# Signed attention of a fused graph network: rows of the selection matmuls split over the two halves of the array, two heads side by side

## Chip, cores and metric

One core of a Trainium2 chip runs the whole program in one launch. The metric is the device time of that launch in microseconds. Engines are called by the names of the profile: PE is TensorE's matmul path, PEld its weight loads, DVE is VectorE, ACT is ScalarE, POOL is GpSimd, SP issues the transfers.

## What is computed

Four graph layers with a residual each, over 3327 nodes with 128 features. The change lies in the third one (`L2`), whose attention has three heads. Cut to that:

```python
for i in range(HEADS):                       # 3 heads
    hW = h @ W[i]
    e_plus  = leaky_relu(concat(hp, hm) @ a[i])   # one score per node j
    e_minus = leaky_relu(concat(hm, hp) @ a[i])
    att = where(edge_adj > 0, e_plus[None, :], -9e15)
    att = where(edge_adj < 0, e_minus[None, :], att)
    att = softmax(att, axis=1)
    support += att * edge_adj @ hW
```

## The kernel before

The scores depend on the column j alone, so a row of the softmax needs only the largest score among its neighbours as its shift. The kernel does not compute that shift exactly. It cuts the range of scores of each head into 14 intervals (`WINDOWS`), keeps exp(score - upper edge) of each node for each interval, and lets each row of the matrix choose its interval. Each such number is split into 3 bf16 parts, so there are 3 parts x 3 heads x 14 intervals = 126 rows (`ROWS`), in the order part, head, interval.

The stages of layer 2, each a block of its own behind a barrier of all engines:

- `signed_sums` (L815 to L912): for each of 26 tiles of nodes and each half of the columns, 4 bf16 matmuls with 18 weight columns and 4 f32 matmuls with 128. An f32 matmul is two MATMUL instructions in the trace, which go over the moving columns twice each.
- `windows_of` (L915 to L987): DVE makes the exponents, ACT the exponentials, and DVE splits them into three bf16 parts (`split_bf16`, L426 to L431: copy, subtract, copy, subtract, copy over 1092 elements), for each of two signs.
- `turn_windows` turns `U3` [nodes, rows] into `UT` [rows, nodes].
- `choose_windows` (L1026 to L1142): streams the adjacency matrix in two halves of the columns. At the end of each half `finish` runs, in 4 units of 416 columns: PE spreads the choices onto the rows with the table `diffs`, once for all heads and once for each head (4 matmuls), and ACT copies each from PSUM; the copies for a head go to `chosen[:, h, :]`.
- `signed_attention` (L1145 to L1273): for each bank of output columns (six of 512 and one of 256) and each tile j of 128 source nodes, and each head h:
  - **select**(j, h), L1249: one bf16 matmul over all 126 rows, `UT` of tile j with `chosen` of head h. Since `chosen[:, h]` is zero in the rows of the other heads, the result is the weight of head h for 128 nodes by 512 columns. It goes to PSUM bank Q + h.
  - **weigh**(j, h), L1206: DVE multiplies it with the positive part of the adjacency tile into `sa_wa`.
  - **multiply**(j, h), L1269: one f32 matmul (two instructions) of `sa_wa` with `h`, added up in PSUM bank ACC + h over all j.

The order on PE is written out by hand: for each j, for each head: select(j + 1, h), multiply(j, h). Select(j + 1, h) waits for weigh(j, h), which empties its bank. At j = 3, 5, 7 a denominator matmul (L1261) comes ahead of that, and at j = 4, 6, 8 DVE does a clip and a reciprocal (L1212, L1215) after the third weigh. After a bank, DVE scales the three sums (L1222), and `project` (L1239) uses them at j = 1 of the next bank. The adjacency matrix has no negative entries here, so the pass `s = 1` isn't run.

Of the kernel before, what the change touches and what calls it, by code (L numbers as in the profile page):

```python
# [5 lines left out]
BF16 = mybir.dt.bfloat16  # L6
# [36 lines left out]
UNITS = 4  # L43
# [6 lines left out]
PAIRED = 32 + SCORES  # L50

# [154 lines left out]
def late_weights(k, c, until_layer3):  # L206

    nc, d = k.nc, k.d
    rows = dict(ln_g=P, ln_b=P)
    kept = dict(l3w1T=(P, D_ATTN), l3w2T=(P, P), l3w3T=(P, D_ATTN), u1T=(P, STEPS * P), u2T=(P, STEPS * P), ln_g=(P, P),  # L210
                ln_b=(P, P))
    passing = dict(paired=(PAIRED, 2 * L2_HEADS), steps=(P, 2 * WINDOWS),
                   diffs=(L2_HEADS * WINDOWS, (L2_HEADS + 1) * ROWS), head_rows=(ROWS, L2_HEADS * P),
                   gat_w=(P, L2_HEADS * P), gat_wT=(P, L2_HEADS * P), gat_a=(P, 2 * L2_HEADS), ewihT=(P, 3 * P),
                   ewhhT=(P, 3 * P), nwihT=(P, 3 * P), nwhhT=(P, 3 * P),
                   **{n: (P, 3) for n in ("ebih", "ebhh", "nbih", "nbhh")})
    c.update((n, k.sb(n + "_sb", list(s))) for n, s in kept.items())
    c.update((n, k.sb(n + "_sb", list(s), ctx=until_layer3)) for n, s in passing.items())
    shapes = {**passing, **kept}
    with ExitStack() as ctx:  # L220
        arrived = k.sem("late_weights", ctx)
        block = ctx.enter_context(nc.Block())

        @block.sync
        def _(sp):
            for n in shapes:
                source = d[n].to_broadcast([P, rows[n]]) if n in rows else d[n]
                sp.dma_start(c[n][:], source).then_inc(arrived, 16)
            sp.wait_ge(arrived, 16 * len(shapes))
# [685 lines left out]
def windows_of(k, c, sp, U3, ind):  # L915
# [4 lines left out]
    with ctx:  # L920
# [30 lines left out]
        def _(dve):  # L951
# [33 lines left out]
            for s in (0, 1):  # L985
                dve.wait_ge(exped, s + 1)
                split_bf16(link, nc, [U3[:, s, :, n, :] for n in range(3)], u[:, s, :, :])  # L987


def turn_windows(k, U3, ident_bf, UT):  # L990

    nc, ctx = k.nc, ExitStack()
    with ctx:
# [3 lines left out]
        @block.tensor  # L997
        def _(pe):
            for s in (0, 1):
                for b, c, w in BANKS:  # L1000
                    if s and b % 2 == 0:
                        pe.wait_ge(taken_dve, b // 2 + 1)
                    elif s:
                        pe.wait_ge(taken_act, b // 2 + 1)
                    for t in range(c // P, (c + w) // P):
                        last = nc.tensor.matmul(k.psf[0:ROWS, t * P:(t + 1) * P],
                                                U3[:, s, t, :, :].rearrange("p s c -> p (s c)"), ident_bf[:, :],
                                                start=True, stop=True)
                    last.then_inc(turned, 1)
# [16 lines left out]
def choose_windows(k, not_ident, U3, ind, diffs, chosen, mass):  # L1026
# [3 lines left out]
    HK = H * WINDOWS  # L1030
    with ctx:
# [77 lines left out]
        def _(pe):  # L1109
            def add_up(ic, j, n, signed):  # L1110
                if j == 0 and ic:
                    pe.wait_ge(taken, ic * UNITS * (H + 1))
                    pe.wait_ge(weighed, ic * UNITS)
                pe.wait_ge(ready, n + 1)
                for s, mat in enumerate((pos, neg) if signed else (pos,)):
# [4 lines left out]
                    for u in range(UNITS):  # L1120
                        at = slice(u * UNIT, (u + 1) * UNIT)
                        last = nc.tensor.matmul(k.ps[0:ROWS, 4 + u, 0:UNIT],
                                                U3[:, s, j, :, :].rearrange("p s c -> p (s c)"), mat[:, n % 2, at],
# [3 lines left out]
            def finish(ic):  # L1127
                for u in range(UNITS):
                    pe.wait_ge(compared, ic * UNITS + UNITS)
                    for h in range(H + 1):  # L1130
                        n = (ic * UNITS + u) * (H + 1) + h
                        if u:
                            pe.wait_ge(taken, n - H)
# [11 lines left out]
def signed_attention(k, c, not_ident, UT, chosen, mass, esT):  # L1145
# [4 lines left out]
    with ctx:  # L1150
# [81 lines left out]
        def _(pe):  # L1232
# [10 lines left out]
            for ic, col, w in BANKS:  # L1243
                def add_up(s, m):
                    def select(j, h):
                        n = ic * T + j
                        if n >= 1:
                            pe.wait_ge(m.weighed, (n - 1) * H + h + 1)
                        nc.tensor.matmul(k.ps[:, Q + h, 0:w], UT[:, s, j * P:(j + 1) * P], chosen[:, h, col:col + w],  # L1249
                                         start=True, stop=True).then_inc(m.selected, 1)  # L1250
                    for h in range(H):
                        select(0, h)
                    for j in range(T):
# [9 lines left out]
                        for h in range(H):  # L1263
                            if j + 1 < T:
                                select(j + 1, h)
                            pe.wait_ge(m.weighed, n * H + h + 1)
                            if s == 0 and j == 0 and ic:
                                pe.wait_ge(drained, (ic - 1) * H + h + 1)
                            nc.tensor.matmul(k.ps[:, ACC + h, 0:w], k.h[:, j, :], wa[:, n % 2, h, 0:w],  # L1269
                                             start=s == 0 and j == 0, stop=False, skip_group_check=True  # L1270
                                             ).then_inc(m.added, 1)
# [128 lines left out]
def layer2(k, c):  # L1400
# [3 lines left out]
    with ExitStack() as ctx:  # L1404
# [3 lines left out]
        with ExitStack() as inner:  # L1408
            UT = k.sb("l2_UT", [ROWS, 2, NP], BF16, ctx=inner)
            chosen = k.sb("l2_chosen", [ROWS, H, NP], BF16, ctx=inner)  # L1410
            mass = k.sb("l2_mass", [ROWS, NP], ctx=inner)
            with ExitStack() as until_chosen:
                U3 = k.sb("l2_U3", [P, 2, T, 3, HK], BF16, ctx=until_chosen)
                ind = k.sb("l2_ind", [P, 2, T, HK], BF16, ctx=until_chosen)
                ident_bf = k.sb("l2_ident", [P, P], BF16, ctx=until_chosen)
                diffs = k.sb("l2_diffs", [HK, (H + 1) * ROWS], BF16, ctx=until_chosen)
# [661 lines left out]
def window_tables(np):  # L2078
# [9 lines left out]
    diffs = np.zeros((H * K, (H + 1) * ROWS), np.float32)  # L2088
# [56 lines left out]
```

## Time and profile before

| | us |
|---|---|
| median of three runs | 3522.57 (3520.54 to 3524.56) |
| the profiled execution | 3520.06 |
| its span, first to last instruction | 3518.2 |

| engine | busy us | share of the span | instructions |
|---|---|---|---|
| PE | 2778.3 | 79% | 22076 |
| DVE | 2543.6 | 72% | 6099 |
| ACT | 1540.6 | 44% | 1692 |

The page gives busy time over the whole span, a mean over four layers with different limits. The change touches only a part of layer 2, so what counts is that part: its start and end in the trace (signed attention runs from 1198.97 to about 1822 us), the share of each engine there, and at the level of single instructions the distance from one start to the next. A matmul's recorded duration runs past the start of the next one, because matmuls are pipelined; the cost of a matmul in a stream is the distance between starts, not its duration.

### The profile page before, as it was taken

Reading aid. Unit: us, or ns where it says so; the run is one execution under the profiler, and the core shown is the slowest. Engines: PE = TensorE matmul, PEld = TensorE weight load, DVE = VectorE, ACT = ScalarE, POOL = GpSimd, SP = SyncE. Lnnn points to the kernel's source line nnn. Section 1 sums busy time; section 2 is a strip of 40 time slices with the busy share of each in tenths; the row PEclk is TensorE's granted clock in tenths of the full one; section 3 lists DMA queues with packets and bytes.
Section 4 is the critical chain, followed back from the end, with each engine's and each line's share of the span. In section 5 each row is a group of like instructions: output and inputs, shape, how many; then the busy total and the mean of one; then the engine's idle time right before and its main releaser. Section 6 shows DMA issues by size and latency. Waiting matters only on the chain. (4 is left out here: it accounts for less than half of the span.)

```text
span 3518.2 us, 59431 instructions
## 1 busy us (share of the span) xinstructions
PE 2778.3 (79%) x22076; PEld 1933.2 (55%) x22076; DVE 2543.6 (72%) x6099; ACT 1540.6 (44%) x1692; POOL 99.0 (3%) x166
## 2 busy tenths in 40 slices
PE   5767999948977899999997458888786578778773
PEld 2335999944433344444453246676675466666673
DVE  6566999962245666777764578988886688989885
ACT  3326999930001000000002266666662667777761
POOL 0000000000000000000000000000000001001000
PEclk9987999978988999999998788998988789999986
DMA  9951433325638522222210022111210212112110
GB/s 381 426 224 32 120 110 102 106 59 185 214 107 321 223 72 75 73 72 75 68 36 0 22 77 79 60 67 71 79 59 1 78 59 79 59 59 79 59 40 20
DMA packets 79509, 363.12 MB, mean 103 GB/s; under 512 B 13688, under 2 KB 19104, under 8 KB 65696
## 3 DMA queue, kind: packets, MB, share of 16 engines
q1 hardware_dynamic: 78016, 358.18, 29.0%
q8 instruction: 117, 1.92, 0.2%
q10 hardware_dynamic: 1248, 1.98, 0.2%
q14 instruction: 128, 1.05, 0.1%
HBM read 358.41 MB, written 1.70 MB: 102 GB/s over the span
## 5 line engine op out<-in xcount | busy, mean ns | idle before, releaser
L1698 ACT ACTIVATE ta_junk<-ta_p,ta_neg_thr 128x3327 bf16<-128x3327 f32 x182 | 559.1, 3072 | 98.4 <-DVE ta_neg_thr L1799 84.2
L1269 PE MATMUL psum<-sa_wa,h 128*128 128x512 f32 (+1 forms) x1092 | 521.3, 564 | 0.0
L1206 DVE SCALAR_TENSOR_TENSOR sa_wa<-sa_adj,psum 128x512 f32<-128x512 f32 (+1 forms) x546 | 343.7, 646 | 163.2 <-PE psum L1249 152.5
L693 ACT ACTIVATE l_sign<-l_lb,l_r 128x896 bf16<-128x896 f32 (+1 forms) x416 | 374.2, 978 | 5.4 <-DVE l_g L638 2.9
L1594 PE MATMUL psum<-l_keys,ta_q 64*128 64x416 f32 x832 | 228.8, 673 | 133.9 <-DVE ta_p L1762 133.9
L1677 ACT COPY ta_pT<-psum 128x512 f32<-128x512 f32 (+1 forms) x364 | 189.3, 556 | 269.5 <-PE psum L1605 267.4
L1269 PEld LDWEIGHTS psum<-sa_wa,h 128*128 128x128 f32 x1092 | 203.2, 192 | 173.3 <-issue 149.3
L1605 PE MATMUL psum<-ident,ta_p 128*128 128x128 f32 x1352 | 207.8, 289 | 105.4 <-ACT ta_pT L1677 66.4
L734 PE MATMUL psum<-l_v,l_g 128*128 x8112 | 277.9, 194 | 10.8 <-DVE l_g L638 10.8
L1229 ACT COPY l_esT<-psum 128x512 f32<-128x512 f32 (+1 forms) x7 | 3.9, 556 | 623.7 <-PE psum L1239 623.7
L734 PEld LDWEIGHTS psum<-l_v,l_g 128*128 128x128 bf16 x8112 | 267.4, 98 | 14.9 <-issue 11.9
L1605 PEld LDWEIGHTS psum<-ident,ta_p 128*128 128x128 f32 x1352 | 158.0, 147 | 144.9 <-ACT ta_pT L1677 83.9
L1903 DVE SCALAR_TENSOR_TENSOR ta_p<-ta_p,ta_cut 128x3327 f32<-128x3327 f32 x52 | 191.5, 3684 | 59.4 <-issue 59.4
L638 DVE TENSOR_TENSOR l_g<-l_sign,l_unmasked 128x896 bf16<-128x896 bf16 (+1 forms) x416 | 218.3, 587 | 12.7
L1848 DVE MAX8 ta_candidates<-ta_chosen 128x8 f32<-128x256 f32 x676 | 225.6, 414 | 0.1
L1249 PE MATMUL psum<-l_chosen,l_UT 126*128 126x512 bf16 (+1 forms) x546 | 199.0, 369 | 31.0 <-DVE sa_wa L1206 20.1
L370 PE MATMUL psum<-pr_adj,l_z 128*128 128x512 f32 (+1 forms) x364 | 164.1, 608 | 68.6 <-DVE l_z L358 68.6
L1594 PEld LDWEIGHTS psum<-l_keys,ta_q 64*128 64x128 f32 x832 | 84.9, 225 | 201.2 <-DVE ta_p L1762 171.6
L1842 DVE SCALAR_TENSOR_TENSOR ta_chosen<-ta_p,ta_high 128x3327 f32<-128x3327 f32 x52 | 191.8, 3688 | 1.8
L1613 PE MATMUL psum<-l_xa,ta_pT 128*128 128x128 f32 x1352 | 188.6, 297 | 0.0
L1613 PEld LDWEIGHTS psum<-l_xa,ta_pT 128*128 128x128 f32 x1352 | 180.2, 213 | 0.3 <-DVE h L1913 0.2
L1631 PEld LDWEIGHTS psum<-hT,l_xf 128*128 128x128 f32 x1352 | 164.8, 204 | 23.8 <-issue 17.9
(358 smaller groups left out, 4314.2 us busy)
## 6 DMA issues: line engine op xcount, KB each, us to landing
hT<-in_adj_tiles SPq DMA_DIRECT2D x52, 1664.0 KB, 6.8
pr_rows<-in_adj SPq DMA_DIRECT2D x26, 1664.0 KB, 16.8
pr_adj<-in_adjT SPq DMA_DIRECT2D x26, 1664.0 KB, 16.7
ss_adj<-in_adjT SPq DMA_DIRECT2D x52, 832.0 KB, 4.4
cw_adj<-in_adjT SPq DMA_DIRECT2D x52, 832.0 KB, 7.1
sa_adj<-in_adjT SPq DMA_DIRECT2D x156, 256.0 KB, 2.7
l_adj<-in_adjT SPq DMA_DIRECT2D x52, 448.0 KB, 3.2
l_adj<-in_adjT SPq DMA_DIRECT2D x52, 384.0 KB, 3.1
```

The lines of the kernel that those rows point to most:

```text
L638: nc.vector.tensor_tensor(g[:, u, h, 0:w], sign[:, u, h, 0:w], unmasked[:, u, 0:w], ALU.is_gt).then_inc(g_ready, 1)
L693: nc.scalar.activation(sign[:, u, h, 0:n * P], lb[:, h, i0 * P:(i0 + n) * P], ACT.Sign, bias=r_of[:, ds(j * H + h, 1)]).then_inc(signs_rea ...
L734: last = nc.tensor.matmul(into, g[:, u, m, at] if m < H else mask[:, u, at], v[:, ds(j, 1), s, cols].rearrange("p o c -> p (o c)"), start= ...
L1206: nc.vector.scalar_tensor_tensor(wa[:, n % 2, h, 0:w], a[:, n % ring, 0:w], 0.0, k.ps[:, Q + h, 0:w], MIN if s else MAX, MUL).then_inc(m.w ...
L1249: nc.tensor.matmul(k.ps[:, Q + h, 0:w], UT[:, s, j * P:(j + 1) * P], chosen[:, h, col:col + w], start=True, stop=True).then_inc(m.selected, 1)
L1269: nc.tensor.matmul(k.ps[:, ACC + h, 0:w], k.h[:, j, :], wa[:, n % 2, h, 0:w], start=s == 0 and j == 0, stop=False, skip_group_check=True). ...
L1594: last = nc.tensor.matmul(k.ps[:, b + half, 0:UNIT], qs[at, i % QUERIES, :], kf[at, u * UNIT:(u + 1) * UNIT], start=True, stop=True)
L1605: last = nc.tensor.transpose(k.ps[:, TB + at % 2, t * P:(t + 1) * P], p[:, i % SLOTS, j * P:(j + 1) * P], k.ident[:, :])
L1613: last = nc.tensor.matmul(k.ps[:, OB, 0:P], pT[:, (i * NB + g) % RING, t * P:(t + 1) * P], xa[:, j, :], start=j == 0, stop=j == T - 1)
L1698: nc.scalar.activation(junk[:, :], row_of(i), func, bias=neg_thr[:, i % 2:i % 2 + 1], accum_out=column).then_inc(counted, 1)
L1842: link(nc.vector.scalar_tensor_tensor(chosen[:, 0:NODES], row_of(i), high[:, t:t + 1], row_of(i), ALU.is_lt, MUL, accum_out=below[:, t:t + ...
L1848: last = nc.vector.max(out=candidates[:, t, 8 * s:8 * s + 8], in_=chosen[:, s * SEGMENT:(s + 1) * SEGMENT])
```

## The change

1. The 126 rows are put in another order (`row_of_window`). Head 0 takes rows 0 to 41, head 1 rows 64 to 105, and head 2 what is left of both halves: rows 42 to 63 and 106 to 125.
2. `chosen` has two buffers instead of three. The first holds the choices of heads 0 and 1 together (their rows don't meet), the second those of head 2. `diffs` has 3 tables instead of 4, and `finish` spreads and copies 3 times for each unit instead of 4.
3. select of head 0 works on rows 0 to 63 alone, that of head 1 on rows 64 to 125, that of head 2 on all 126 as before.
4. The order on PE is now, for each j: select(j + 1, 0), select(j + 1, 1), multiply(j, 0), multiply(j, 1), select(j + 1, 2), multiply(j, 2).
5. The split into bf16 parts writes rows that are no longer contiguous over the heads. A copy or subtraction over 1092 elements (26 tiles x 42) becomes 3 or 4 over 364 or fewer (26 x 14, and for head 2 in the middle part 26 x 8 and 26 x 6).

```diff
+LOWER, UPPER = slice(0, P // 2), slice(P // 2, ROWS)
+def row_of_window(part, h, w):
+    n = part * WINDOWS + w
+    if h < 2:
+        return h * (P // 2) + n
+    middle = P // 2 - 3 * WINDOWS
+    return 3 * WINDOWS + n if n < middle else P // 2 + 3 * WINDOWS + n - middle
...
-                split_bf16(link, nc, [U3[:, s, :, n, :] for n in range(3)], u[:, s, :, :])
+                for part in range(3):
+                    spans = [span for h in range(H) for span in window_spans(part, h)]
+                    for at, row, n in spans:
+                        link.count(nc.vector.tensor_copy(U3[:, s, :, row:row + n], u[:, s, :, at:at + n]))
+                    link.settle()
+                    if part == 2:
+                        continue
+                    for at, row, n in spans:
+                        rest = u[:, s, :, at:at + n]
+                        link.count(nc.vector.tensor_tensor(rest, rest, U3[:, s, :, row:row + n], SUB))
+                    link.settle()
...
-                    for h in range(H + 1):
-                        n = (ic * UNITS + u) * (H + 1) + h
+                    for h in range(TABLES):
+                        n = (ic * UNITS + u) * TABLES + h
...
-                        nc.tensor.matmul(k.ps[:, Q + h, 0:w], UT[:, s, j * P:(j + 1) * P], chosen[:, h, col:col + w],
-                                         start=True, stop=True).then_inc(m.selected, 1)
+                        rows = (LOWER, UPPER, slice(0, ROWS))[h]
+                        nc.tensor.matmul(k.ps[:, Q + h, 0:w], UT[rows, s, j * P:(j + 1) * P],
+                                         chosen[rows, h // 2, col:col + w], start=True, stop=True
+                                         ).then_inc(m.selected, 1)
...
-                        for h in range(H):
-                            if j + 1 < T:
-                                select(j + 1, h)
-                            pe.wait_ge(m.weighed, n * H + h + 1)
...
+                        if j + 1 < T:
+                            select(j + 1, 0)
+                            select(j + 1, 1)
+                        multiply(j, 0)
+                        multiply(j, 1)
+                        if j + 1 < T:
+                            select(j + 1, 2)
+                        multiply(j, 2)
...
-                row = part * H * K + h * K + w
+                row = row_of_window(part, h, w)
...
-                for table in (0, h + 1):
+                for table in (0, 1 if h < 2 else 2):
```

## Rows read from the trace of the kernel before

**Rows 1.** Busy time by stretch: start:end, length, each engine (instructions), granted clock, DMA
```profile
1198.97:1821.70 622.73, 591.41 (x1716) 268.41 (x1716) 436.04 (x632) 3.52 (x6) 0.00 (x0) 0.99 0.26 72
```

**Rows 2.** Who waited for whom in signed attention: total us, times, longest
```profile
DVE sa_wa L1206 <- PE psum L1249: 152.5, 344, 4.2
```

**Rows 3.** Timeline, one head's turn in the steady loop: start, us, engine, line, operation
```profile
1402.14 0.38 PE L1249 MATMUL psum<-l_chosen,l_UT 126*128 126x512 bf16 x1
...
1402.36 1.02 PE L1269 MATMUL psum<-sa_wa,h 128*128 128x512 f32 x2
...
1403.22 0.38 PE L1249 MATMUL psum<-l_chosen,l_UT 126*128 126x512 bf16 x1
```

**Rows 4.** Timeline of PE in `signed_sums`: weights of 18 and of 128 columns in turn
```profile
1000.74 0.87 PE L901 MATMUL psum<-ss_pos,l_zs 128*18 128x416 bf16 x4
1001.54 3.06 PE L906 MATMUL psum<-ss_adj,h 128*128 128x416 f32 x8
1004.53 0.87 PE L901 MATMUL psum<-ss_pos,l_zs 128*18 128x416 bf16 x4
```

**Rows 5.** Timeline of PE in `choose_windows`: weights of 42 and of 126 columns in turn
```profile
1140.05 0.88 PE L1119 MATMUL psum<-cw_pos,l_ind 128*42 128x416 bf16 x4
1140.87 0.92 PE L1122 MATMUL psum<-cw_pos,l_U 128*126 128x416 bf16 x4
1141.71 0.88 PE L1119 MATMUL psum<-cw_pos,l_ind 128*42 128x416 bf16 x4
```

**Rows 6.** Timeline of PE in layer 3: matmuls over 64 rows between others over 128
```profile
2090.57 0.28 PE L1591 MATMUL psum<-l_key_mean,ta_q 128*128 128x1 f32 x2
2090.78 1.67 PE L1594 MATMUL psum<-l_keys,ta_q 64*128 64x416 f32 x8
2092.37 0.49 PE L1637 MATMUL psum<-u1T_sb,ta_sumsT 128*128 128x128 f32 x2
2092.70 0.39 PE L1639 MATMUL psum<-ident,ta_sumsT 128*128 128x128 f32 x2
```

**Rows 7.** Timeline around a reciprocal (j = 4 to 6 of one bank of 512)
```profile
1408.39 0.38 PE L1249 MATMUL psum<-l_chosen,l_UT 126*128 126x512 bf16 x1
...
1410.13 3.35 DVE L1215 RECIPROCAL sa_rden<-sa_rden 128x512 f32<-128x512 f32 x1
...
1413.40 3.01 DVE L1206 SCALAR_TENSOR_TENSOR sa_wa<-sa_adj,psum 128x512 f32<-128x512 f32 x5
...
1414.08 0.39 PE L1249 MATMUL psum<-l_chosen,l_UT 126*128 126x512 bf16 x1 [0.36 <-DVE sa_wa L1206]
...
1414.31 1.02 PE L1269 MATMUL psum<-sa_wa,h 128*128 128x512 f32 x2
...
1416.25 0.38 PE L1249 MATMUL psum<-l_chosen,l_UT 126*128 126x512 bf16 x1
```

**Rows 8.** Timeline, first tile of a bank of 512
```profile
1393.08 0.10 PEld L1249 LDWEIGHTS psum<-l_chosen,l_UT 126*128 126x128 bf16 x1 [0.90 <-DVE sa_wa L1206]
```

**Rows 9.** Timeline, steady loop of the bank of 256 columns
```profile
1797.14 0.27 PE L1249 MATMUL psum<-l_chosen,l_UT 126*128 126x256 bf16 x1
...
1797.69 0.27 PE L1249 MATMUL psum<-l_chosen,l_UT 126*128 126x256 bf16 x1
```

**Rows 10.** Timeline, one unit of `finish` in `choose_windows`, and the start of the next
```profile
1127.38 0.59 DVE L1081 TENSOR_TENSOR l_mass<-psum,cw_any_head 126x416 f32<-126x416 f32 x1 [1.01 <-ACT cw_any_head L1102]
1127.47 1.32 ACT L1106 CAST l_chosen<-psum 126x416 bf16<-126x416 f32 x3
...
1129.24 0.59 DVE L1081 TENSOR_TENSOR l_mass<-psum,cw_any_head 126x416 f32<-126x416 f32 x1 [1.26 <-ACT cw_any_head L1102]
```

**Rows 11.** Timeline of DVE in `windows_of`: operations over 364 and over 1092 elements
```profile
1043.83 0.54 DVE L982 TENSOR_TENSOR wo_u<-wo_et,wo_upper 128x364 f32<-128x364 f32 x1
1044.29 0.53 DVE L983 TENSOR_TENSOR l_ind<-wo_et,wo_lower 128x364 bf16<-128x364 f32 x1
...
1046.25 1.29 DVE L431 TENSOR_TENSOR wo_u<-wo_u,l_U 128x1092 f32<-128x1092 f32 x1
```

More of the change, by code:

```diff
@@ L50, with window_spans @@
 PAIRED = 32 + SCORES
+LOWER, UPPER = slice(0, P // 2), slice(P // 2, ROWS)
[5 more added lines that the diff above has]
+    return 3 * WINDOWS + n if n < middle else P // 2 + 3 * WINDOWS + n - middle
+def window_spans(part, h):
+    spans, w = [], 0
+    while w < WINDOWS:
+        n = 1
+        while w + n < WINDOWS and row_of_window(part, h, w + n) == row_of_window(part, h, w) + n:
+            n += 1
+        spans.append((h * WINDOWS + w, row_of_window(part, h, w), n))
+        w += n
+    return spans
 class Chain:
@@ L212, in late_weights @@
     passing = dict(paired=(PAIRED, 2 * L2_HEADS), steps=(P, 2 * WINDOWS),
-                   diffs=(L2_HEADS * WINDOWS, (L2_HEADS + 1) * ROWS), head_rows=(ROWS, L2_HEADS * P),
+                   diffs=(L2_HEADS * WINDOWS, 3 * ROWS), head_rows=(ROWS, L2_HEADS * P),
                    gat_w=(P, L2_HEADS * P), gat_wT=(P, L2_HEADS * P), gat_a=(P, 2 * L2_HEADS), ewihT=(P, 3 * P),
@@ L1029, in choose_windows @@
     H, ring = L2_HEADS, 4
-    HK = H * WINDOWS
+    HK, TABLES = H * WINDOWS, 3
     with ctx:
@@ L1111, in add_up @@
                 if j == 0 and ic:
-                    pe.wait_ge(taken, ic * UNITS * (H + 1))
+                    pe.wait_ge(taken, ic * UNITS * TABLES)
                     pe.wait_ge(weighed, ic * UNITS)
@@ L1122, in add_up @@
                         last = nc.tensor.matmul(k.ps[0:ROWS, 4 + u, 0:UNIT],
-                                                U3[:, s, j, :, :].rearrange("p s c -> p (s c)"), mat[:, n % 2, at],
+                                                U3[:, s, j, :], mat[:, n % 2, at],
                                                 **group)
@@ L1129, in finish @@
                     pe.wait_ge(compared, ic * UNITS + UNITS)
-                    for h in range(H + 1):
-                        n = (ic * UNITS + u) * (H + 1) + h
+                    for h in range(TABLES):
+                        n = (ic * UNITS + u) * TABLES + h
                         if u:
-                            pe.wait_ge(taken, n - H)
+                            pe.wait_ge(taken, n - TABLES + 1)
                         nc.tensor.matmul(k.ps[0:ROWS, h, 0:UNIT], diffs[:, h * ROWS:(h + 1) * ROWS],
@@ L1248, in select, with multiply @@
                             pe.wait_ge(m.weighed, (n - 1) * H + h + 1)
-                        nc.tensor.matmul(k.ps[:, Q + h, 0:w], UT[:, s, j * P:(j + 1) * P], chosen[:, h, col:col + w],
-                                         start=True, stop=True).then_inc(m.selected, 1)
+                        rows = (LOWER, UPPER, slice(0, ROWS))[h]
+                        nc.tensor.matmul(k.ps[:, Q + h, 0:w], UT[rows, s, j * P:(j + 1) * P],
+                                         chosen[rows, h // 2, col:col + w], start=True, stop=True
+                                         ).then_inc(m.selected, 1)
+                    def multiply(j, h):
+                        n = ic * T + j
+                        pe.wait_ge(m.weighed, n * H + h + 1)
+                        if s == 0 and j == 0 and ic:
+                            pe.wait_ge(drained, (ic - 1) * H + h + 1)
+                        nc.tensor.matmul(k.ps[:, ACC + h, 0:w], k.h[:, j, :], wa[:, n % 2, h, 0:w],
+                                         start=s == 0 and j == 0, stop=False, skip_group_check=True
+                                         ).then_inc(m.added, 1)
                     for h in range(H):
@@ L2087, in window_tables @@
     steps = np.zeros((P, 2 * K), np.float32)
-    diffs = np.zeros((H * K, (H + 1) * ROWS), np.float32)
+    diffs = np.zeros((H * K, 3 * ROWS), np.float32)
     head_rows = np.zeros((ROWS, H * P), np.float32)
```

13 lines of the change are left out of this document (4 added, 9 removed).

## The prediction

> **What bounds the kernel now.** I read the views in this order: first the stretches, to see which engine fills the stage that the change touches; then the waits, to see who is late there; then the timeline of one steady turn; then the places where that turn is broken. Signed attention takes 622.7 us of the span, and PE is recorded busy for 591.4 of them, at a mean granted clock of 0.99, so nearly all of it at the 2.4 GHz level [rows 1]. DVE is busy for 436.0 us and waits mostly for a select on PE, 152.5 us in 344 waits [rows 2]. So PE sets the time. One head's turn takes 1.08 us from select to select: 0.22 us for the select, 0.86 us for the f32 multiply [rows 3]. That is 512 columns once and 2 x 512 columns twice, 2560 passes of a column in 1.08 us, or 0.42 ns each; the select is 0.216 us. I use this rate for every stream at the high clock. The turn has no bubble: select over 126 rows and multiply over 128 follow each other at stream rate.
>
> The loop is broken at two places. A clip and a reciprocal of 3.35 us on DVE put it behind PE three times a bank, so from one third-head select to the one two tiles later it takes 7.86 us [rows 7]; two tiles and a denominator matmul would stream in 6 x 1.08 + 0.86 = 7.34. At the start of a bank PE waits for the first weigh [rows 8].
>
> **The select pair: what it removes.** Selects of heads 0 and 1 stand next to each other on different halves of the rows. Layer 3 does this already with 64-row f32 matmuls: eight instructions (four in each half, 832 passes each) take 1.59 us up to the next matmul [rows 6]. One after the other they would need 8 x 832 x 0.42 = 2.80 us, side by side 1.40. So the halves do run together, and each tile saves one select: 0.216 us, less some 0.007, the distance between the starts of two such partners in the trace; 0.209.
>
> **What it adds: two changes of the array's shape for each tile.** Now PE goes from matmuls on the full array to ones on half of the rows and back, for every tile. What a change costs stands in three places. In `signed_sums`, 4 x 416 passes (0.70 us) with 18 weight columns take 0.80, and 8 x 832 passes (2.80) with 128 f32 columns take 2.99: 0.10 and 0.19 over [rows 4]. In `choose_windows` 0.70 us of passes take 0.82 with 42 columns and 0.84 with 126 [rows 5]: 0.12 and 0.14. In layer 3, on the 64-row shape itself, the eight take 1.59 instead of 1.40, and the two L1637 instructions behind them take 0.33 for 2 x 256 passes (0.22), 0.11 over [rows 6]. All of it fits one reading: a change costs about 0.09 us until the array has run empty, whichever dimension changes, and then the first weight load, otherwise hidden behind the matmul ahead, is exposed: 0.10 to 0.11 for 128 f32 columns, 0.05 for 126 bf16 columns, next to nothing for 18. A select's own 128-column bf16 load, exposed after a wait, costs only 0.01 (0.23 to the next start instead of 0.22) [rows 7, 3]. So entering the pair costs 0.09 + 0.01 = 0.10, and leaving it for the f32 multiply 0.09 + 0.11 = 0.20. **Sum c = 0.30 us for each tile, against 0.209 saved: +0.09.** Low bound: the loads hide after all, c = 0.19 (-0.02 a tile). High bound: the half-height bf16 load costs what the 126-column one does [rows 5], c = 0.34. The entry on 64 rows with bf16 weights isn't in the trace; I take 0.10 since the load is of the same kind as the select's.
>
> The Trainium skill speaks against the change here: "TensorEngine Tiling (Array Packing)", section "Key Properties", says that changing the tiling mode, not merely the tile, drains TensorE. The trace agrees, with the 0.09 us a change above [rows 4 to 6].
>
> The third select keeps 126 rows and stands between multiplies, without a change [rows 3].
>
> **The new order: the stalls.** multiply(j, 0) now stands behind select(j + 1, 1), which waits for weigh(j, 1), one weigh later than before. Weighs follow each other in 3.01 / 5 = 0.60 us [rows 7]. In the steady loop DVE has the slack (3 x 0.60 us of work in 3.3 us). It counts where PE waits for DVE. After a reciprocal PE went on at 1414.08, after the first of five weighs [rows 7]; now it goes on after the second, 0.60 later. From there to the third-head select it was two turns, 2.17 us; now it is one pair and two multiplies, 0.22 + 0.20 + 1.73 = 2.15, the entry's drain lying inside the stall. So each of the three reciprocal cycles of a bank becomes 7.86 + 0.60 - 0.02, about **+0.6**, and the changes of shape in its two tiles cost nothing more. At the start of a bank the second tile's pair waits for the second weigh instead of the first [rows 8]: **+0.6**.
>
> **Attention summed.** Of the 25 tiles of a bank with a select ahead, 6 lie in the three cycles. For a bank of 512: 19 x 0.09 = 1.7, 3 x 0.6 = 1.75, start 0.6; 4.1 us, six times 24.7. In the bank of 256 a turn is 0.55 us [rows 9] and a select 0.108, so a tile gains 0.101 and loses 0.30: 19 x 0.20 = 3.8, its cycles some 0.45 each (its weighs follow in about half of 0.60) and its start 0.3: 5.4. Together **+30**. Written with c: about 154c - 16.
>
> **finish.** A unit had four copies on ACT and PE waiting on them, 1.86 us from one mass product to the next, three copies of it 1.32 us busy [rows 10]. One goes, at 0.40 (they overlap a little): 8 units, **-3.2**. Both finishes are taken as hidden by nothing: the sums of the next half on PE, and behind the last one the attention, start only after it. If transfers of the second half, which go on meanwhile, set the pace there, the first finish gives nothing back and the gain is 1.6.
>
> **The split.** 5 operations become 17 for each sign: 24 more in all on DVE, with the other engines behind a barrier. Operations of 364 elements follow in 0.46 us; at the slope of 1.04 ns an element ((1.29 - 0.53) / 728) 0.38 of that is work, so 0.08 is fixed [rows 11]. 24 x 0.08 = **+1.9**. Below: 0, if small ones overlap better. Above: +5, if runs of 14 elements take away the copy's faster rate. The smaller cast of `diffs` and its load are worth a tenth of a us.
>
> **Total:** 30 - 3.2 + 1.9 = **+29 us**; as a formula 154c - 17. The profiled execution's 3520.06 would become 3549; from the median of 3522.57, 2.5 higher, 3551. I put it at 3550.
>
> **Rivals.**
> - *Faster: the shape changes cost nothing behind a bf16 pair.* They decide alone: at c = 0.11 change and cost are even, below it the kernel gains. At c = 0 a tile gains 0.209, a bank of 512 -4.0 + 1.2 + 0.6 = -2.2, the last one -0.9; with the -1.3 of the rest that is -15: 3507. For it: the pair in rows 6 does run side by side, and nothing in the trace enters 64 rows with bf16. Against: every one of the three places shows the drain, the third on 64 rows. The skill's same page, "Theoretical Speedup", gives up to 2x for a contraction of 64 or less; by that alone the result would be this one.
> - *Drains only.* The loads are pulled ahead while the array drains, c = 0.19: 154 x 0.19 - 17 = +12, 3534. Against: rows 6, where 0.11 follows the 0.09.
> - *Not side by side.* The second select has a wait of its own, which the second half in layer 3 hasn't, and could start only after the first. Then 0.209 more in all tiles: (19 + 3) x 0.209 x 6 + 22 x 0.1 = +30 on top, 3580. Against: that wait is fulfilled over 1 us earlier in the steady loop.
> - *The clock falls at bank changes.* PE's pauses there grow by 0.6 us. A mean of 0.99 over 622.7 us leaves some 12 us at the 1.2 GHz level now [rows 1]. If four more of the six changes of bank bring 4 us each at that level, PE does half of them less work: 4 x 2 = +8, 3558.
>
> **How the numbers follow.** Forecast 0.64 (3550, with c from 0.28 to 0.34 and the split's bounds: 3546 to 3560); faster 0.07; drains only 0.12; not side by side 0.08; clock 0.09. The range 3530 to 3562 takes in forecast, drains only and clock: 0.85. Bound of what can be told from no change: 0.2%, 7 us. Faster: the first rival. Same: part of the second, if the split and finish fall well, 0.06. Slower: the rest, 0.87.
>
> **What would show it.** PE's timeline in the steady loop: two selects some 0.01 us apart, 0.4 us to the multiply, a tile in 3.33 us instead of 3.24. If the tile takes 3.0, the first rival; 3.2, drains only; 3.5, not side by side. The reciprocal's cycle 8.45 instead of 7.86, a unit of finish 1.46 instead of 1.86, 17 operations a sign in the split. The prediction is wrong if a tile is shorter than 3.24 us, or if the stalls don't grow.

## The result: 1.1% slower, and the profile after

| | us | ratio to before |
|---|---|---|
| before | 3521.56 (3513.47 to 3524.56) | |
| changed | 3560.89 (3556.10 to 3564.01) | 1.0113, 95% interval 1.0094 to 1.0132 |

39 us slower, where 29 were forecast; the time lies in the range. Three executions of kernels with cut reciprocals further down ran far longer, at a low granted clock (4247 to 11724 us), and stand in no number here. The profiled execution's span is 3556.5 us, 38.3 more than before.

Signed attention by stretch (start:end, length, busy time and instructions of PE, PEld, DVE, ACT, POOL, then granted clock, DMA share, GB/s), which answers to [rows 1]:

```profile
1203.77:1863.20 659.43, 625.57 (x1715) 249.65 (x1716) 424.75 (x632) 3.51 (x6) 0.00 (x0) 0.97 0.25 68
```

From the first select to the last multiply it takes 659.4 us. The same stretch of before, 1198.97 to 1819.48, took 620.5: +38.9. What lies ahead of it took 4.8 us more and what lies behind it 5.4 less, so on balance the loss of 38.3 us is that of attention. The steady loop, timeline of PE (start, us, line), against [rows 3]:

```profile
1416.86 0.38 PE L1282 MATMUL psum<-l_chosen,l_UT 126*128 126x512 bf16 x1
...
1417.08 1.02 PE L1291 MATMUL psum<-sa_wa,h 128*128 128x512 f32 x2
...
1418.03 0.39 PE L1282 MATMUL psum<-l_chosen,l_UT 64*128 64x512 bf16 x2
...
1418.35 1.12 PE L1291 MATMUL psum<-sa_wa,h 128*128 128x512 f32 x2
...
1420.17 0.38 PE L1282 MATMUL psum<-l_chosen,l_UT 126*128 126x512 bf16 x1
```

The two selects of heads 0 and 1 share 0.39 us: they do run side by side. But 0.95 us lie between the multiply's start and the pair's, where 0.86 are streamed, and 0.32 between the pair's start and the next multiply's, where 0.22 are. That first multiply is recorded 0.10 us longer, for its weight load. The tile takes 3.31 us instead of 3 x 1.08 = 3.235.

A reciprocal's cycle, against 7.86 us in [rows 7]. The pair is torn apart by DVE:

```profile
1424.35 0.38 PE L1282 MATMUL psum<-l_chosen,l_UT 126*128 126x512 bf16 x1
...
1430.05 0.39 PE L1282 MATMUL psum<-l_chosen,l_UT 64*128 64x512 bf16 x1 [0.28 <-DVE sa_wa L1238]
1430.64 0.39 PE L1282 MATMUL psum<-l_chosen,l_UT 62*128 62x512 bf16 x1 [0.20 <-DVE sa_wa L1238]
1430.95 1.98 PE L1291 MATMUL psum<-sa_wa,h 128*128 128x512 f32 x4
1432.77 0.38 PE L1282 MATMUL psum<-l_chosen,l_UT 126*128 126x512 bf16 x1
```

1432.77 - 1424.35 = 8.42 us. At a change of bank, and in `finish` and the split, against [rows 8, 10, 11]:

```profile
1405.85 3.07 DVE L1238 SCALAR_TENSOR_TENSOR sa_wa<-sa_adj,psum 128x512 f32<-128x512 f32 x5
1406.58 0.09 PEld L1282 LDWEIGHTS psum<-l_chosen,l_UT 64*128 64x128 bf16 x1 [2.46 <-DVE sa_wa L1238]
...
1407.18 0.09 PEld L1282 LDWEIGHTS psum<-l_chosen,l_UT 62*128 62x128 bf16 x1 [0.51 <-DVE sa_wa L1238]
...
1407.57 2.93 PE L1291 MATMUL psum<-sa_wa,h 128*128 128x512 f32 x3
```
```profile
1138.50 0.59 DVE L1113 TENSOR_TENSOR l_mass<-psum,cw_any_head 126x416 f32<-126x416 f32 x1 [0.85 <-ACT cw_any_head L1134]
1138.58 0.91 ACT L1138 CAST l_chosen<-psum 126x416 bf16<-126x416 f32 x2
...
1139.94 0.59 DVE L1113 TENSOR_TENSOR l_mass<-psum,cw_any_head 126x416 f32<-126x416 f32 x1 [0.85 <-ACT cw_any_head L1134]
```
```profile
1048.11 1.43 DVE L1018 TENSOR_TENSOR wo_u<-wo_u,l_U 128x364 f32<-128x364 f32 x3
1049.57 0.94 DVE L1012 CAST l_U<-wo_u 128x364 bf16<-128x364 f32 x4
```

A unit of `finish` takes 1.44 us instead of 1.86. Three subtractions of 364 elements take 1.43 us, where one of 1092 took 1.29. The three f32 instructions behind 1407.57 take 2.93 us, about twice what they take in the steady loop (1.02 for two): the granted clock had fallen to the 1.2 GHz level. It does so at all six changes of bank (the eight us from the first select of each bank on; clock in the third column from the right):

```profile
1304.11:1312.11 8.00, 7.49 (x13) 2.84 (x14) 3.77 (x6) 0.00 (x0) 0.00 (x0) 0.57 0.12 35
1403.70:1411.70 8.00, 5.62 (x13) 2.16 (x13) 5.19 (x9) 0.00 (x0) 0.00 (x0) 0.79 0.13 36
1507.14:1515.14 8.00, 7.27 (x15) 2.91 (x16) 3.77 (x6) 0.00 (x0) 0.00 (x0) 0.79 0.17 40
1606.79:1614.79 8.00, 7.28 (x16) 2.86 (x17) 3.89 (x7) 0.00 (x0) 0.00 (x0) 0.79 0.16 40
1706.55:1714.55 8.00, 7.13 (x12) 2.72 (x13) 3.77 (x6) 0.00 (x0) 0.00 (x0) 0.57 0.14 36
1807.65:1815.65 8.00, 7.59 (x22) 3.92 (x23) 2.69 (x9) 0.58 (x1) 0.00 (x0) 0.79 0.13 35
```

In the trace of before the clock fell at two of the six, the first and the last; the other four windows stay at 1.00:

```profile
1295.88:1303.88 8.00, 7.87 (x18) 3.33 (x19) 3.86 (x6) 0.00 (x0) 0.00 (x0) 0.79 0.25 67
1768.85:1776.85 8.00, 7.64 (x25) 4.34 (x26) 3.34 (x9) 0.59 (x1) 0.00 (x0) 0.79 0.12 35
```

Over the whole attention stretch the mean granted clock leaves 15.4 us at the lower level in before and 39.8 us in the changed kernel (0.988 of 620.5 us, 0.970 of 659.4).

One more difference lies ahead of attention. PE loads the first weights of the interval choice at 1075.06 and then stands still for 4.71 us with nothing to wait for (PEld):

```profile
1075.06 0.11 PEld L1151 LDWEIGHTS psum<-cw_pos,l_ind 128*42 128x42 bf16 x1 [9.18 <-issue]
1079.87 0.11 PEld L1151 LDWEIGHTS psum<-cw_pos,l_ind 128*42 128x42 bf16 x1 [4.71 <-issue]
```

The first matmul of that stage, after and before (PE):

```profile
1079.87 1.54 PE L1151 MATMUL psum<-cw_pos,l_ind 128*42 128x416 bf16 x4 [13.81 <-issue]
```
```profile
1070.83 1.57 PE L1119 MATMUL psum<-cw_pos,l_ind 128*42 128x416 bf16 x4 [8.93 <-issue]
```

### The profile page after: what moved, and what is told of

Read it like the earlier page. It is cut to its first block and busy times, and to the rows that moved or that the text cites. A ratio compares the mean times of both kernels' runs of the same rounds, so it can differ in the third digit from the quotient of the medians.

```text
span 3556.5 us, 59431 instructions
## 1 busy us (share of the span) xinstructions
PE 2804.9 (79%) x22068; PEld 1909.7 (54%) x22068; DVE 2533.8 (71%) x6123; ACT 1536.8 (43%) x1684; POOL 96.9 (3%) x166
## 5 line engine op out<-in xcount | busy, mean ns | idle before, releaser
L1238 DVE SCALAR_TENSOR_TENSOR sa_wa<-sa_adj,psum 128x512 f32<-128x512 f32 (+1 forms) x546 | 332.4, 644 | 213.6 <-PE psum L1282 204.3
L1291 PEld LDWEIGHTS psum<-sa_wa,h 128*128 128x128 f32 x1092 | 195.8, 194 | 182.5 <-issue 128.3
L756 PE MATMUL psum<-l_v,l_g 128*128 x8112 | 276.6, 194 | 12.1 <-DVE l_g L660 12.1
L660 DVE TENSOR_TENSOR l_g<-l_sign,l_unmasked 128x896 bf16<-128x896 bf16 (+1 forms) x416 | 218.3, 587 | 12.7
L1282 PE MATMUL psum<-l_chosen,l_UT 64*128 64x512 bf16 (+1 forms) x546 | 147.7, 375 | 34.9 <-DVE sa_wa L1238 24.3
```

Of the source, the lines that this page charges most:

```text
L660: nc.vector.tensor_tensor(g[:, u, h, 0:w], sign[:, u, h, 0:w], unmasked[:, u, 0:w], ALU.is_gt).then_inc(g_ready, 1)
L756: last = nc.tensor.matmul(into, g[:, u, m, at] if m < H else mask[:, u, at], v[:, ds(j, 1), s, cols].rearrange("p o c -> p (o c)"), start= ...
L1238: nc.vector.scalar_tensor_tensor(wa[:, n % 2, h, 0:w], a[:, n % ring, 0:w], 0.0, k.ps[:, Q + h, 0:w], MIN if s else MAX, MUL).then_inc(m.w ...
```

## The experiments

Theory: the loss is the sum of the shape changes (c = 0.29 us a tile against 0.209 saved), the order's stalls, and, from the trace after, the falls of the clock. Rivals: one of these carries all, the pair saves nothing, or the first profile's falls of the clock were an accident.

The attention stretch in each kernel, from the first select to the last multiply, by windows. In this order: after_again, full_rows, same_half, selects_first, finish_and_split, order_only. Each fence is of one kernel; columns as above.

```profile
1205.97:1864.87 658.90, 624.80 (x1716) 249.04 (x1716) 424.73 (x632) 3.51 (x6) 0.00 (x0) 0.97 0.25 68
```
```profile
1202.48:1831.17 628.69, 593.49 (x1715) 269.80 (x1716) 424.85 (x632) 3.51 (x6) 0.00 (x0) 0.99 0.26 71
```
```profile
1204.64:1885.28 680.64, 653.44 (x1716) 250.63 (x1716) 424.74 (x632) 3.52 (x6) 0.00 (x0) 0.97 0.24 66
```
```profile
1207.62:1834.11 626.49, 603.13 (x1716) 247.87 (x1716) 411.12 (x632) 3.52 (x6) 0.00 (x0) 0.98 0.26 72
```
```profile
1207.54:1831.74 624.20, 593.91 (x1716) 269.88 (x1716) 436.56 (x632) 3.51 (x6) 0.00 (x0) 0.98 0.26 72
```
```profile
1201.33:1831.16 629.83, 595.34 (x1716) 269.90 (x1716) 424.48 (x632) 3.52 (x6) 0.00 (x0) 0.99 0.26 71
```

**full_rows.** The changed kernel without the 64-row selects.

```diff
-                        rows = (LOWER, UPPER, slice(0, ROWS))[h]
+                        rows = slice(0, ROWS)
```

> The changed kernel, but all three selects take all 126 rows (heads 0 and 1 share a buffer, so their sums come out mixed; the work is the same). New order, finish and split stay; no change of the array's shape is left. Theory (shape changes cost about 0.30 us a tile, the order adds stalls): a steady tile goes back from 3.315 to 3.235 us; the reciprocal cycles stay at about 8.45 and the bank start stays late, so against the kernel before +15.7 for the stalls, -3.2 for finish, +1.6 for the split: about 3536. If the falls of the granted clock at bank changes come from the longer stalls, they stay, and it is about 3545. Rival (the shape changes cost nothing, the order costs all): tile 3.315, 3561 as the changed kernel. Rival (low clock comes from the shape changes): few falls and 3536.

Its whole time says nothing: with heads 0 and 1 mixed, layer 3 gets other data, its search runs more rounds, and the kernel took 5937.22 us. This holds for same_half (5619.32) and finish_and_split (5934.15) too, so of these three only the stretch above is compared. Attention takes 628.7 instead of 659.4 us: the shape changes and what hangs on them are 30.7 of the 38.9. A tile is back at 3.23 us, and the cycle is 8.23 instead of 8.42. The 8.45 expected here was wrong. PE goes on after the second weigh as in the changed kernel, but without a change of shape behind it:

```profile
1438.00 0.39 PE L1282 MATMUL psum<-l_chosen,l_UT 126*128 126x512 bf16 x1 [0.21 <-DVE sa_wa L1238]
1438.23 1.88 PE L1291 MATMUL psum<-sa_wa,h 128*128 128x512 f32 x4
1439.95 0.38 PE L1282 MATMUL psum<-l_chosen,l_UT 126*128 126x512 bf16 x1
```

From the late select 1 to the third-head select it takes 1.95 us here and 1432.77 - 1430.64 = 2.13 in the changed kernel. The clock fell at one of six changes of bank, and 12.0 us of the stretch are at the lower level. So the longer stalls alone don't make it fall. The 30.7 us are then 12.7 of steady tiles (added up below), 4.0 in the 21 cycles (0.19 each), and 13.9, half of the 27.8 us less at the lower clock.

**order_only.** The kernel before with the order of the changed one, nothing else.

```diff
-                        for h in range(H):
-                            if j + 1 < T:
-                                select(j + 1, h)
-                            multiply(j, h)
+                        if j + 1 < T:
+                            select(j + 1, 0)
+                            select(j + 1, 1)
+                        multiply(j, 0)
+                        multiply(j, 1)
+                        if j + 1 < T:
+                            select(j + 1, 2)
+                        multiply(j, 2)
```

> The kernel before with nothing but the new order on PE: select 0, select 1, multiply 0, multiply 1, select 2, multiply 2, all selects over 126 rows. Theory (the order costs only where PE waits for DVE): a steady tile stays at 3.235 us. The trace of full_rows, which has the same order, gave 8.23 us for a reciprocal cycle instead of 7.86, since select 0 still goes ahead of the wait: +0.37 for each of 21 cycles and 7 bank starts, about +10, 3531. Rival (the order is free, the shapes cost all): 3522.

3529.70 against 3520.18: ratio 1.0022 (1.0013 to 1.0031), +9.5 us; attention +9.3. That is 21 cycles at the 0.37 (0.21 in the bank of 256) that full_rows showed, 7.3 us, and some 2 us at the starts of bank.

**same_half.** Head 1's select on the same rows as head 0's.

```diff
-                        rows = (LOWER, UPPER, slice(0, ROWS))[h]
+                        rows = (LOWER, LOWER, slice(0, ROWS))[h]
```

> The changed kernel, but select of head 1 reads rows 0 to 63 like that of head 0 (its result is then wrong; the work is the same). The two 64-row selects can't run side by side. Theory (the pair runs side by side in the changed kernel and saves one select): their starts lie 0.22 us apart instead of 0.003, a tile takes 3.315 + 0.21 = 3.53 us, and the kernel 3561 + 30 = 3591. Rival (side by side gives nothing): 3561.

Timeline of PE, one tile:

```profile
1429.82 0.38 PE L1282 MATMUL psum<-l_chosen,l_UT 126*128 126x512 bf16 x1
...
1430.99 0.60 PE L1282 MATMUL psum<-l_chosen,l_UT 64*128 64x512 bf16 x2
1431.53 1.98 PE L1291 MATMUL psum<-sa_wa,h 128*128 128x512 f32 x4
1433.35 0.38 PE L1282 MATMUL psum<-l_chosen,l_UT 126*128 126x512 bf16 x1
```

The pair takes 0.60 us instead of 0.39, a tile 3.53 instead of 3.31. So side by side saves 0.21 us, all that it can; "not side by side" falls. Attention grew by 21.2 us, 9 less than expected: the cycles around a reciprocal stayed at 8.43 us, since a pair that is torn apart there has no gain left to lose (that is 4 of the 9), and the clock fell at five changes of bank (34.8 us at the lower level instead of 39.8, some 2.5). The rest isn't accounted for.

**selects_first.** All three selects ahead of the multiplies.

```diff
                         if j + 1 < T:
                             select(j + 1, 0)
                             select(j + 1, 1)
+                            select(j + 1, 2)
                         multiply(j, 0)
                         multiply(j, 1)
-                        if j + 1 < T:
-                            select(j + 1, 2)
                         multiply(j, 2)
```

> The changed kernel with select of head 2 straight behind the pair, then the three multiplies. The same two changes of shape a tile, but what follows the second is a bf16 load, and the f32 load of the first multiply is made during select 2. Theory (a change is 0.09 us of drain plus the exposed load): a tile loses the exposed f32 load of 0.10 and gets 0.01, 3.315 to 3.225 us. The cycle around a reciprocal takes about 8.05 us, the bank start waits for the third weigh, 1.2 us later than before the change: about +9 against before, 3531, and 3539 if the clock falls at bank changes as often as in the changed kernel. Rival (a change costs 0.15 us as such, whatever load follows): tile stays at 3.31, 3545 or more.

Timeline of PE, two tiles:

```profile
1416.55 0.71 PE L1282 MATMUL psum<-l_chosen,l_UT 64*128 64x512 bf16 x3
1417.10 2.74 PE L1291 MATMUL psum<-sa_wa,h 128*128 128x512 f32 x6
1419.77 0.71 PE L1282 MATMUL psum<-l_chosen,l_UT 64*128 64x512 bf16 x3
```

A tile of 1419.77 - 1416.55 = 3.22 us: the same two changes of shape, but 0.09 us cheaper a tile, because a bf16 load follows the second one and the f32 load is made under the third select. So the price of a change depends on what follows it, by the size forecast for the exposed f32 load, and the rival of a fixed price falls. 3530.84 us, ratio 1.0024 (1.0015 to 1.0033) against before: 30 us better than the changed kernel though the clock fell at six of six changes; 14 of them are the cheaper tiles (0.093 x 150), the rest lies in the cycles (7.5 to 8.2 us) and the starts of bank.

**finish_and_split.** The changed kernel with full rows and the old order; what is left is three tables and the finer split (`rows = slice(0, ROWS)`, and select(j + 1, h), multiply(j, h) for each h again).

> The changed kernel with the old order on PE and all selects over 126 rows (heads 0 and 1 come out mixed). Left of the change: three tables instead of four in finish, and the finer split. Theory: -3.2 + 1.6 = -1.6 us, 3520, same as before within what can be told; signed attention as before, a tile 3.235 and a reciprocal cycle 7.86. Rival (the 5 us by which the adjacency stream of the interval choice started later in the changed kernel's trace belong to the new row layout): 3525.

Its attention takes 624.2 us, 3.7 over before, with four falls of the clock and the tile at 3.235. The stretches ahead: from the first matmul of a `finish` to the first of what follows it 6.95 and 6.57 us instead of 8.19 and 8.42 (-3.1), the split +1.6, and the first matmul of the interval choice 14.1 us after the last turn (the last matmul of `turn_windows`, from start to start) instead of 9.1: the rival's 5 us are there, without pairs and without the new order.

**split_only.** The kernel before with the split in 17 operations a sign.

```diff
-                split_bf16(link, nc, [U3[:, s, :, n, :] for n in range(3)], u[:, s, :, :])
+                for part in range(3):
+                    spans = [(h * K, K) for h in range(H)]
+                    if part == 1:
+                        spans[2:] = [(2 * K, 8), (2 * K + 8, 6)]
+                    for at, n in spans:
+                        link.count(nc.vector.tensor_copy(U3[:, s, :, part, at:at + n], u[:, s, :, at:at + n]))
...
```

> The kernel before with the split into bf16 parts done by 17 operations a sign of the same sizes as in the changed kernel, in the old row layout. Nothing else. Theory: +1.6 us in the split, 3522. And it tells where the 5 us come from by which the first sum matmul of the interval choice was late in all kernels with the new layout (9.2 us after the last turn before, 14 to 15 us after): if the 24 more instructions on DVE do it, 3526 and 14 us here; if not, 9.2.

3525.39 against 3522.21 (ratio 1.0015, 1.0004 to 1.0026). The split is 1.6 us longer as in the changed kernel, and from the last turn to the first sum 9.0 us: the split isn't what delays PE there. The median rose by 3.2 us, 1.6 more than the split itself; part of that lies in the 52 turns behind it, which take 5.46 us from the first start to the last instead of 4.70, at a granted clock of 0.52 instead of 0.62. The rest is at the edge of what can be told.

**after_padded.** Code that isn't run: one more matmul a unit in the signed branch of the interval choice.

```diff
+                    if signed:
+                        if u:
+                            pe.wait_ge(taken, (ic * UNITS + u) * TABLES - TABLES + 1)
+                        nc.tensor.matmul(k.ps[0:ROWS, 0, 0:UNIT], diffs[:, 0:ROWS],
+                                         reached[:, u * UNIT:(u + 1) * UNIT], start=True, stop=True)
```

> The changed kernel with one more matmul a unit in the signed branch of the interval choice on PE, which isn't taken on this input: what runs is unchanged, and the jump over that branch is as long as in the kernel before (the third instead of the fourth table had made it 8 matmuls shorter). Theory (PE stops for 4.8 us between the first weight load and the first matmul behind that jump, since the code is fetched a second time there, and where the jump lands decides that): from the last turn to the first sum matmul 9.2 us as before instead of 14 to 15, and the kernel 3557. Rival (the stop comes from the row layout or the buffers' places, whatever the code's length): 14 to 15 us and 3562.

Timeline of PE, from the last turn to the first sum:

```profile
1061.25 5.78 PE L1038 MATMUL psum<-l_ident,l_U 128*126 128x128 bf16 x52 [26.03 <-PEq L1470]
1075.69 1.57 PE L1151 MATMUL psum<-cw_pos,l_ind 128*42 128x416 bf16 x4 [8.67 <-issue]
```

The gap is 8.67 us instead of 13.81, and the first two weight loads follow each other again. 3554.93 us, ratio 1.0095 (1.0078 to 1.0111): 6 below the changed kernel, though the intervals overlap. In the traces, attention starts 3.7 us earlier, counted from the last turn, so the stages behind the stop make good some of it. The stop depends on how long the code is that is jumped over, or on where the code behind it then lies; the two changed together.

The DMA view tells more of the stop. From the last turn to the first sum, the queue q8 of the kind `instruction` moves packets of 16 KB (here with their number, MB and share): two in the changed kernel (1065.75 to 1079.87), one in after_padded (1066.71 to 1075.69):

```profile
q8 instruction: 2, 0.03, 0.9%
```
```profile
q8 instruction: 1, 0.02, 0.7%
```

The second packet lies inside the stop, at 1077.53. The same holds in all fourteen kernels: in the nine with a gap of 13.9 to 15.2 us from the last turn's start to the first sum's, a second packet starts 2.3 to 2.6 us ahead of the first sum; in the five with a gap of 9.0 to 9.6 us (before, order_only, before_quarters, split_only, after_padded) there is only one. This supports the reading that PE waits for a second fetch of code; that PE waits for this very packet no view says.

**after_again and after_warm.** The changed kernel once more, and with three extra f32 matmuls a bank in PE's pauses at the change of bank, into a PSUM bank that nobody reads then.

```diff
+                    def keep_busy(times):
+                        pe.wait_ge(clipped, ic * H if times == 1 else (ic + 1) * H)
+                        for _ in range(times):
+                            nc.tensor.matmul(k.ps[:, DEN, 0:w], c["head_rows"][:, 0:P], mass[:, col:col + w],
+                                             start=True, stop=True)
...
+                        if s == 0 and j == 0 and ic:
+                            keep_busy(1)
...
+                    if s == 0:
+                        keep_busy(2)
```

> The changed kernel once more, unedited, beside the two above: 3561. Its profile tells whether the clock falls again at all six changes of bank (theory), or at one or two as in the kernel before (rival: the first profile was an accident).

> The changed kernel with three extra f32 matmuls a bank whose result nobody reads (into the denominator's bank, free there): two behind the last multiply, one ahead of the second tile's select pair. They fill PE's pauses at the change of bank (2.2 us and more than 2 us); each takes 0.86 us, so they should delay nothing by more than some 0.3 us a bank. Theory (some 11 us of the loss are falls of the granted clock at the changes of bank): the falls go, attention 659 -> 649 us, the kernel 3551. Rival (the falls are an accident of the profiled run and cost nothing in the median): 3561 to 3564.

after_again: 3563.62 (ratio 1.0121, 1.0102 to 1.0141), attention 658.9, the clock at the lower level at five of six changes. So it was no accident. after_warm, first the windows of the attention stretch and of the start of the third bank, then the timeline of PE there:

```profile
1206.95:1854.26 647.31, 627.18 (x1751) 251.45 (x1752) 424.93 (x632) 3.52 (x6) 0.00 (x0) 0.99 0.25 69
1406.17:1414.17 8.00, 8.00 (x22) 3.06 (x22) 3.88 (x7) 0.19 (x1) 0.00 (x0) 1.00 0.26 68
```
```profile
1404.08 1.88 PE L1299 MATMUL psum<-l_mass,head_rows_sb 126*128 126x512 f32 x4
1406.17 0.71 PE L1282 MATMUL psum<-l_chosen,l_UT 64*128 64x512 bf16 x3 [0.20 <-issue]
1406.72 1.02 PE L1299 MATMUL psum<-l_mass,head_rows_sb 126*128 126x512 f32 x2
```

More work and less time: 3548.72 us, 1.0087 (1.0071 to 1.0103), 12 to 15 below the changed kernel, attention -11.6 to -12.1. The intervals just touch; the slowest execution of after_warm, 3556.10, lies below the fastest of after_again, 3556.48. The clock stays at the 2.4 GHz level at all six changes, and 12.5 us of the stretch are at the lower level instead of 39.8. Useless matmuls in a pause of PE paid for themselves. The Trainium skill's page "TensorE: Matmul & The Clock Gate", section "HAM oscillation — how this bites in real kernels", says that idle gaps of PE bring the lower clock back. The traces agree in part: filling the gaps took the falls from six to none, but full_rows has the gaps (2.03 us at the third bank, 2.17 in the changed kernel) and fell once.

**The reciprocals cut.** Each in four pieces of a quarter of the columns, one a tile from j = 5 to 16; in the kernel before, the changed kernel, and selects_first.

```diff
+                        if s == 0 and 5 <= j < 5 + 4 * H:
+                            h, part = divmod(j - 5, 4)
+                            piece = slice(part * w // 4, (part + 1) * w // 4)
+                            dve.wait_ge(clipped, ic * H + h + 1)
+                            nc.vector.reciprocal(rden[:, h, piece], rden[:, h, piece]).then_inc(divided, 1)
...
-                            dve.wait_ge(clipped, ic * H + h + 1)
-                            nc.vector.reciprocal(rden[:, h, 0:w], rden[:, h, 0:w]).then_inc(divided, 1)
```

> The kernel before, with each reciprocal cut into four of a quarter of the columns, one behind the weighs of each tile from j = 5 to 16, instead of a whole one at j = 4, 6 and 8. Same arithmetic. Theory (PE waits there since 3.35 us on DVE come at once): the cycles shrink from 7.86 to what PE streams, 7.34 with and 6.47 without a denominator matmul, some 2.9 us a bank of 512: -18, 3503. Rival (the waits move elsewhere): 3521.

> The changed kernel with the reciprocals cut and spread in the same way. Theory (part of the loss is the longer wait around a reciprocal): cycles of 8.43 us become 7.49 and 6.63, 3.7 us a bank of 512 and 1.5 in the last: -24 against the changed kernel, 3537, and 33 over the kernel before with the same cut. What is left over that one are the shape changes in all 25 tiles of a bank (2.0 a bank, 4.6 in the last), the start, and the clock. Rival (the waits don't matter): 3561.

> The changed kernel with all three selects ahead of the multiplies and the reciprocals cut and spread. Theory: a tile of 3.22 us all through; against selects_first (3531) the cycles lose about 2 us a bank of 512: 3519, still over the kernel before with cut reciprocals (3503), because the bank start waits for the third weigh and the bank of 256 columns loses 0.1 us a tile. Rival (side by side pays once the waits are gone): at or below 3503.

| kernel | us | ratio to before (95%) | attention, us |
|---|---|---|---|
| before_quarters | 3491.59 | 0.9917 (0.9902 to 0.9932) | 601.5 |
| first_quarters | 3497.12 | 0.9930 (0.9916 to 0.9943) | 606.5 |
| after_quarters | 3523.98 | 1.0008 (0.9998 to 1.0018) | 629.5 |

The attention stretch of before_quarters, columns as above:

```profile
1198.87:1800.35 601.48, 585.53 (x1715) 269.20 (x1716) 434.82 (x695) 3.51 (x6) 0.00 (x0) 0.99 0.27 75
```

All cycles go back to what PE streams (in before_quarters 3.24 and 4.09 us for a tile without and with a denominator, in after_quarters 3.31 and 4.17). Attention lost 19.0 us in before_quarters, as expected (18), and 29.9 in after_quarters, where 24 were expected. The cycles gave back 25 of these; the rest is mostly the clock, at the lower level for 31.3 us instead of 39.8, half of which is 4. The medians fell further, by 29, 37 and 34 us against their partners before, changed and selects_first. In the traces 9, 5 and 16 us of it lie behind attention, in stages that these edits don't touch (1689, 1689 and 1684 us from the last multiply to the end, against 1699, 1693 and 1700). That part is open, and all three forecasts missed it. first_quarters came out below the 3503 that was to speak for the pair, but only by that part: before_quarters is 5.5 us faster still, its slowest execution of 3494.59 ahead of the other's fastest of 3495.05. So the pair doesn't pay with the waits gone either, and before_quarters is the fastest kernel here.

## Why the prediction was right

**The pair.** Right: side by side, 0.209 us saved (same_half measured 0.21).

**The shape changes.** Right in kind and size. c was forecast as 0.30, drain and exposed load; a tile of 3.315 us gives c = 3.315 - 3.235 + 0.209 = 0.289. selects_first took the exposed f32 load away alone and got 3.22. "Drains only" and "the shape changes cost nothing" fall. That a half-height bf16 load is cheap, the one part without a row, held. Steady tiles: 19 x 0.08 x 6 = 9.1, and 19 x 0.19 = 3.6 in the bank of 256; 12.7 us, where 14 were forecast.

**The stalls.** The cycle of 8.42 against 8.45 forecast, 0.57 x 18 + 0.4 x 3 = 11.5 us in all; forecast 11.8. full_rows divides it: 0.37 a cycle is the order, 0.19 the change of shape behind the late select, as the prediction had it in its 2.15 us from there to the third head (2.13 in the trace).

**finish and split.** -3.1 and +1.6, forecast -3.2 and +1.9.

**What failed is one term and one omission.** The term: "The clock falls at bank changes" stood as a rival with a chance of 0.09 and +8, outside the sum. It doesn't exclude the forecast but comes on top of it. Attention's 38.9 less 12.7 and 11.5 leave 14.7 for starts of bank and clock, where the start's 0.6 a bank was all that the sum had (4). after_warm puts 12 on the clock, and so does the granted clock itself: half of 39.8 - 15.4 us. What I argued from, that PE's pause grows by 0.6 us, wasn't the point either: full_rows has the pause and one fall. In the kernels without 64-row selects (before, split_only, finish_and_split, full_rows, order_only, before_quarters) the clock fell at 12 of 36 changes of bank; in those with them, without the extra matmuls (seven profiles), at 36 of 42. It is a tendency and no rule: finish_and_split fell at four of six without them, first_quarters at three of six with them. What it is about them, the drains or selects that take half the time and so leave PE less busy around the pause, isn't told apart. The omission: 5.0 us of standing still behind a jump over code that a part of the change had made shorter; no view of the kernel before shows that.

Sum from the trace, in order: 1.7 us more ahead of the change, 1.6 in the split, 0.8 in the turns behind it, 5.0 in the stop, 1.2 less in the sums that follow, 3.1 less in `finish`, 38.9 more in attention, 5.4 less behind it: 38.3, the difference of the spans; the medians say 39.3.

That the time lies in the range is in part luck. 3560.89 is 1.1 us below its upper end and outside the 3546 to 3560 given for the forecast itself. The terms that the sum had came to about 25 us instead of 29, and 17 came from what it lacked, clock and stop.

## What to carry to other kernels

Two matmuls on half of the rows each run side by side for the time of one, but entering and leaving that shape costs what fits a drained array and an exposed weight load: here 0.29 us a round trip against 0.21 saved. The first full-array matmul behind it should be one with a cheap weight load: with a bf16 one the tile came out about even, 3.22 us against 3.235. For more than that, more than one select would have to be saved for each round trip; this is an estimate from these numbers, no run here does it. Before packing matmuls, look at what breaks the stream: cutting the three long reciprocals on DVE was worth 19 us in attention alone, where the whole change was forecast to bring 15 if changes of shape had cost nothing.

## What the runs showed of the hardware that was not expected

- The granted clock fell at 36 of 42 changes of bank in kernels with half-row matmuls and at 12 of 36 in those without; three extra f32 matmuls a bank (0.86 us each) brought it to 0 of 6 and the time down by 12 us or more.
- Shortening code that isn't run brought PE a stop of 4.7 us between a weight load and its matmul; 8 more matmuls in the branch not taken removed it (13.81 to 8.67 us). A second 16 KB packet on the instruction queue q8 lies in that gap in the nine kernels with the stop and in none of the five without.
- Half-row matmuls whose second partner waits for DVE lose all of the gain: the recorded starts lie 0.59 us apart, and the cycle took 8.42 us where full-array selects in the same order took 8.23.
